# A bias added by TensorE instead of GpSimd in a pipelined delta-rule layer

## What was changed

The bias is kept as one row, four times side by side (1 x 512), beside a row of 128 ones. TensorE adds the product of the two to ps_h behind the add of w. GpSimd's add and the tile w1b go. The tile w1 gets two buffers, so that ScalarE writes w of segment s-3 into one while TensorE reads w of segment s-4 from the other; ScalarE now waits for the linear of two segments earlier. The load of the bias to all partitions becomes four loads of one row.

```diff
-        bias_b = sb("bias_b", [P, D])
+        bias_row, ones_row = sb("bias_row", [1, J, D]), sb("ones_row", [1, P])
-        w1 = sb("w1", [P, J, D])
+        w1 = [sb(f"w1{p}", [P, J, D]) for p in range(2)]
-        w1b = sb("w1b", [P, J, D])
 # loads
-                 (wsc[:], wscale.partition_broadcast(P)), (bias_b[:], bias.partition_broadcast(P))]
+                 (wsc[:], wscale.partition_broadcast(P))] + [
+                 (bias_row[:, j, :], bias.rearrange("(a d) -> a d", a=1)) for j in range(J)]
 # TensorE
+            pe.wait_ge(init_ok, 4)
...
                 if has(-4):
-                    pe.wait_ge(w1b_ok, s - 3)
+                    pe.wait_ge(w1_ok, s - 3)
                     wait(pe, h_ok, done(s))
                     wait(pe, yout_ok, s - 4)
-                    add(ps_h, w1b, True)
+                    add(ps_h, w1[par], True)
+                    mm(ps_h[:], ones_row[:], bias_row[:].rearrange("p j d -> p (j d)"), start=False, stop=False)
 # ScalarE
-                    wait(sc, w1b_ok, s - 3)
-                    tiles(ACT.Identity, w1, tok_z, scale_of=rs_z, bias_of=nmean_rs[:, 0:J]).then_inc(w1_ok, 1)
+                    wait(sc, lin_ok, s - 4)
+                    tiles(ACT.Identity, w1[1 - par], tok_z, scale_of=rs_z, bias_of=nmean_rs[:, 0:J]).then_inc(w1_ok, 1)
...
-                    activation(xs[:], w1[:].rearrange("p j d -> p (j d)"), ACT.Copy,
+                    activation(xs[:], w1[1 - par][:].rearrange("p j d -> p (j d)"), ACT.Copy,
 # GpSimd
-                if has(-4):
-                    n = s - 4
-                    pool.wait_ge(w1_ok, n + 1)
-                    wait(pool, lin_ok, n)
-                    tt(w1b[:], w1[:], bias_b[:].unsqueeze(1).broadcast_to([P, J, D]), ALU.add).then_inc(w1b_ok, 1)
-            every_iteration(pool, body, {3: lambda: pool.wait_ge(w_in, WEIGHTS)})
+            every_iteration(pool, body)
 # VectorE
+            V.memset(ones_row[:], 1.0).then_inc(init_ok, 1)
```

More of the change, by code:

```diff
@@ L212, in build @@
         exp_ok, quant_ok = sem("exp_ok"), sem("quant_ok")
-        xqtr_ok, xqT_ok, lin_ok, w1b_ok = (sem(n) for n in ("xqtr_ok", "xqT_ok", "lin_ok", "w1b_ok"))
+        xqtr_ok, xqT_ok, lin_ok = (sem(n) for n in ("xqtr_ok", "xqT_ok", "lin_ok"))
         rmean_ok, ssr_ok = sem("rmean_ok"), sem("ssr_ok")
@@ L515, in silu_gate @@
                     activation(gate[c % 2][:], from_gate[:], ACT.Silu).then_inc(silu_ok, 1)
-            sc.wait_ge(init_ok, 3)
+            sc.wait_ge(init_ok, 4)
             def silu_projection(n, i):
@@ L790, in scale_weights @@
                 V.tensor_tensor(w8part[2][:], w8t[:], w8part[1][:], ALU.subtract).then_inc(w_scaled, 1)
-            dve.wait_ge(init_ok, 3)
+            dve.wait_ge(init_ok, 4)
             def body(s, par, pair_of, has):
```

## The program it belongs to

```python
h = x + attn(x)                    # rmsnorm, q/k/v/beta, delta rule over 512 steps, @ Wo
y = rmsnorm(h)
h = h + silu(y @ Wg) * (y @ Wu) @ Wd
w = layernorm(x + h)
w_q = clip(w / input_scale, -448, 448).astype(float8_e4m3fn) * input_scale
lin = einsum("bsi,oi->bso", w_q, weight_fp8 * weight_scale) + bias
out = layernorm(w + lin)
```

## Where the time went without the edit

| | before |
|---|---|
| median of 3 runs | 701.77 us (701.28 to 703.10) |
| the profiled execution, its own time | 704.25 us |
| span of its trace | 702.5 us |
| mean granted TensorE clock | 0.901 |
| busy: TensorE / VectorE / ScalarE / GpSimd | 506.0 / 524.9 / 425.7 / 498.7 us |
| share of the span, by engine, in the chain that ended last | PE 39%, DVE 27%, ACT 11%, POOL 11%, issue 5%, SPq 3%, DMA 2% |

### Its profile

The page is one execution under the profiler, slowest core; times in us unless marked ns, Lnnn a source line. Parts: engine busy times, 40 slices in busy tenths (PEclk is TensorE's granted clock), DMA queues, the critical chain, the costliest instruction groups (busy, mean ns, idle before and its releaser), DMA issues.

```text
span 702.5 us, 8899 instructions
## 1 busy us (share of the span) xinstructions
PE 506.0 (72%) x2113; PEld 307.8 (44%) x2113; DVE 524.9 (75%) x1351; ACT 425.7 (61%) x1394; POOL 498.7 (71%) x348
## 2 busy tenths in 40 slices
PE   2604166888788888888888888897978787884821
PEld 1101134463545454545454545554545554543411
DVE  5028998988896989897979797979898999712142
ACT  4525043647467677768686858586867473656633
POOL 0062858584969898978898988979898995553530
PEclk9856596989899999999999999999999999997955
DMA  4562316342506071707171707061617111020001
GB/s 113 108 117 47 77 40 122 61 101 48 114 24 139 26 146 32 151 15 144 36 149 30 149 11 152 26 127 34 127 35 140 47 37 45 16 60 0 16 15 30
DMA packets 205716, 51.07 MB, mean 73 GB/s; under 512 B 163168, under 2 KB 205408, under 8 KB 205664
## 3 DMA queue, kind: packets, MB, share of 16 engines
q1 hardware_dynamic: 205664, 50.50, 34.1%
HBM read 27.93 MB, written 22.54 MB: 72 GB/s over the span
## 4 chain that ended last, share of the span: by engine, by line
PE 39%; DVE 27%; ACT 11%; POOL 11%; issue 5%; SPq 3%; DMA 2%; DVEq 0%; ACTq 0%; POOLq 0%
PE ps_p L343 14%; POOL qs_prod L728 8%; DVE states L871 6%; DVE outer_bank L862 5%; PE ps_g L358 5%; PE ps_g L359 4%; PE ps_z L375 4%; DVE ws_prod L855 4%; DVE scan_bank L860 3%; DVE act L889 2%; PE ps_x L358 2%; PE ps_p L359 2%; PE ps_p L371 2%; ACT sqT L539 2%; PE ps_x L390 2%
## 5 line engine op out<-in xcount | busy, mean ns | idle before, releaser
L343 PE MATMUL ps_p<-qs_prod,ident 128*128 128x256 f32 x512 | 135.1, 423 | 63.9 <-POOL qs_prod L728 51.3
L871 DVE TENSOR_TENSOR states<-states,outer_bank 128x128 f32<-128x128 f32 x512 | 145.2, 284 | 11.2
L728 POOL TENSOR_TENSOR qs_prod<-states,qn_rows 128x2048 f32<-128x2048 f32 x32 | 144.9, 4543 | 8.4 <-DVE states L871 8.4
L343 PEld LDWEIGHTS ps_p<-qs_prod,ident 128*128 128x128 f32 x512 | 106.1, 212 | 96.9 <-POOL qs_prod L728 51.3
L860 DVE TENSOR_REDUCE scan_bank<-ws_prod 128x64 f32<-128x576 f32 x128 | 97.0, 758 | 3.3
L855 DVE TENSOR_TENSOR ws_prod<-scan_bank,states 128x512 f32<-128x512 f32 x128 | 88.3, 690 | 4.9
L862 DVE TENSOR_TENSOR outer_bank<-scan_bank,kb_rows 128x512 f32<-128x512 f32 x128 | 88.9, 694 | 2.3
L720 POOL TENSOR_TENSOR act<-pool_gate,pool_up 128x512 f32<-128x512 f32 x32 | 40.4, 1273 | 69.2 <-ACT pool_up L512 67.8
L663 POOL TENSOR_TENSOR wu_rows<-raw,rs 128x512 f32<-128x512 f32 x16 | 23.2, 1452 | 74.0 <-DVE nmean_rs L823 71.9
L698 POOL TENSOR_TENSOR wu_rows<-wu_rows,solve_tmp 128x768 f32<-128x768 f32 (+2 forms) x48 | 63.7, 1326 | 3.8
L523 ACT ACTIVATE qkvT<-ps_x 128x512 f32<-128x512 f32 x32 | 18.9, 590 | 74.5 <-PE ps_x L371 71.4
(11 more groups left out here) (114 smaller groups left out, 1156.8 us busy)
## 6 DMA issues: line engine op xcount, KB each, us to landing
d_qkv<-qkvT SPq DMA_DIRECT2D x48, 256.0 KB, 4.7
raw<-d_qkv SPq DMA_DIRECT2D x32, 384.0 KB, 4.1
xa<-in_L_attn_hidden_states SPq DMA_DIRECT2D x64, 64.0 KB, 2.7
d_o<-o_lane SPq DMA_DIRECT2D x16, 256.0 KB, 2.2
xr<-in_L_attn_hidden_states SPq DMA_DIRECT2D x64, 64.0 KB, 2.2
oT<-d_o SPq DMA_DIRECT2D x16, 256.0 KB, 3.4
out<-yout SPq DMA_DIRECT2D x64, 64.0 KB, 3.0
d_stat<-ssT SPq DMA_DIRECT2D x32, 32.0 KB, 1.9
```

What stands on the lines that cost most here:

```text
L343: last = mm(ps_o, ident[:], qs_prod[half][:, k, :], start=(k == 0), stop=(k == DK - 1))
L728: tt(qs_prod[half][:].rearrange("p k (t s v) -> p t s v k", s=SL, v=DK), states[:, t0:t0 + HALF].rearrange("p t (s v k) -> p t s v k", s=S ...
L871: V.tensor_tensor(states[:, t0 + i, :], states[:, (t0 + i - 1) % T, :], outer[:, i, :], ALU.subtract).then_inc(scan_ok, 1)
```

## Expected

A ring through GpSimd, TensorE and ScalarE was taken to pace steady iterations at 34.9 us; the loss falls in the drain. 1.7 + 3.4 + 0.3 = 5.4 us gives 707.2, less clock and load gains 706.8 us, range 703.9 to 708.4.

## Timing with the edit

Slower: a run takes 1.2% more time than it did.

| | before | after |
|---|---|---|
| median | 702.37 us (701.28 to 703.10, 4 runs) | 710.92 us (710.23 to 711.20, 4 runs) |
| ratio | | 1.0122, 95% interval 1.0104 to 1.0139 |
| the profiled execution, its own time | 704.25 us | 711.20 us |
| span of its trace | 702.5 us | 709.5 us |
| mean granted TensorE clock | 0.901 | 0.901 |

The kernel got 8.55 us slower by the medians. The two traces differ by 7.0 us; the traced execution of the kernel before was itself 1.9 us above its median.

The account below looks back on a forecast made before the run.

Parts of the forecast that it names:

- GpSimd's 1.28 us would win nothing: Steady iterations: the removed add's 1.28 us stands ahead of GpSimd's idle 2.77 us waiting for ScalarE's pool_up, so nothing is won.
- the product fits into 1.83 us of TensorE's idle time: Steady iterations: the 0.86 us product precedes TensorE's idle 1.83 us before the read-out, fitting with about 1 us to spare.
- Each of the four passes of the drain costs 0.86 us at the high clock and 1.7 us at the low one: Drain chain: product between w and linear, two passes at high clock 1.7 us, two at low clock 3.4 us.
- A clock that rises earlier takes 0.4 us back: TensorE's clock rising a little earlier, with overlapped weight loads, lowers the forecast from 707.2 to 706.8 us.
- The last two scan iterations pass on 0.3 us: Last two scan stages, where VectorE's norm stands in the chain: may add about 0.3 us, an estimate.
- The strongest way to no slowdown: Drain: one-row product costs a quarter of 128 rows, drain grows 1.3 us, to 703.1 us; chance within 0.3%: 0.13.

## Afterwards

### Why the prediction was right in direction and short in size

The main cause of the 8.55 us (702.37 to 710.92) is the product's own time in the drain. The last 92 us of the program, behind GpSimd's last read-out, took 91.86 us before and 99.35 us after; with the product left out of the last four iterations they took 91.97 us, and with the product only in those four the kernel still took 711.13 us against 702.35. With no product anywhere, and no add on GpSimd either, it took 704.65 us, so the four products of the drain cost 711.13 - 704.65 = 6.5 us by the medians. A smaller part lies ahead of the drain: with the product left out of the last four iterations the kernel still took 706.64 us, 2.0 us more than without any product.

- *GpSimd's 1.28 us would win nothing, since it waits for ScalarE behind the place of the add.* Right. With the add gone and no product in its place the kernel took 704.65 us against 702.35, and a steady iteration in which the clock didn't fall stayed at 34.9 us. After the change the freed time was an idle stretch before the next preparation, most of it a wait for VectorE's norm (2.04 us), where the forecast had it in the wait for ScalarE.
- *In a steady iteration the product fits into 1.83 us of TensorE's idle time.* Right, though 0.68 us were left where the forecast had about 1: an iteration in which the clock didn't fall stayed at 34.9 us. Not foreseen was what the busier engine did to its clock. Ten iterations were compared, from GpSimd's read-out of segment 3 to that of segment 13. Before, in three of them the clock fell to its low level just after that idle time, and the read-out sums, which are on the path, took 5.41 us in place of 3.72. After, it fell in three too, but right behind the one-row product, during down, where 0.7 us of idle time took up part of it: such an iteration took 35.6 us in place of 36.6. In the first of the ten it fell behind 4.2 us of idle time in every kernel, and this iteration took 37.7 us before and 36.6 after; kernels with the product and without it lie at either figure, so these 1.2 us can't be laid to it. Together the ten iterations took 4.0 us less in the trace after the change.
- *Each of the four passes of the drain costs 0.86 us at the high clock and 1.7 us at the low one, taking one row to stream as slowly as 128 rows; 5.1 us.* This is the main step that failed, on the small side: the price was that of a product with 128 rows. A one-row product costs more than one of 128 rows: 1.05 + 0.11 us at the high clock and 2.00 + 0.12 us at the low one, where the second figure is what the linear behind it lost. The four passes cost 1.16 + 1.07 + 2.12 + 2.12 = 6.5 us (in the second, down behind it was 0.09 us shorter). With 128 rows the same passes cost 0.86, 0.77, 0.81 and 1.26, 3.7 us.
- *A clock that rises earlier takes 0.4 us back.* Wrong in sign for the one-row form. In the iteration where the last gate and up products start at the low clock, it rose later, and they took 1.0 us more; in the last two passes it stayed at 0.50 throughout. With the bias on all 128 rows the clock did rise in the last two passes, and the linear took 0.68 and 0.84 us where it had taken 1.29 before. The forecast holds in that one trace and not for the kernel that was changed.
- *The last two scan iterations pass on 0.3 us.* Too little by far. From the read-out of segment 13 to GpSimd's last one they passed on 2.9 us in the trace (32.10 to 34.51 us, 37.57 to 38.08 us). Of the first 2.4 us, 1.0 is VectorE's norm, which now idles 1.16 us for the squares that ScalarE takes of down's result, and down comes one product later than before; 1.4 is the gate and up products, which began at the low clock. The first of these iterations took between 31.9 and 38.0 us over all kernels, 34.0 without any product, so the clock's part can't be laid to the product.

In sum the forecast was 706.8 us in a range that ended at 708.4, and 710.9 was measured. The place of the loss was read rightly. Three terms were off to the same side in the traces: the product in the drain (5.1 us forecast, 6.5 measured), the clock there (0.4 us back forecast, 1.0 us lost) and the last two scan iterations (0.3 us forecast, 2.9 measured); the price of the product alone would have left the time within the range. The forecast had no term for the ten iterations, where the traces show 4.0 us less. The strongest way to no slowdown was that one row streams in a quarter of the time. The single records speak against it: 0.587 us at the shortest for one pass of the one-row product, 0.592 us for one of 128 rows.

A fall of the clock behind the idle time, in the timeline of TensorE before the change:

```profile
402.62 5.41 PE L343 MATMUL ps_p<-qs_prod,ident 128*128 128x256 f32 x16 [1.82 <-POOL qs_prod L728]
```

The norm's wait, in the timeline of VectorE in a steady iteration; the first line is of before, where the norm followed the scan without a wait, the other two are of after the change:

```profile
333.99 0.30 DVE L806 TENSOR_SCALAR scan_bank<-sumsq 128x136 f32<-128x136 f32 x1
...
331.71 0.76 DVE L858 TENSOR_REDUCE scan_bank<-ws_prod 128x64 f32<-128x576 f32 x1
333.34 0.30 DVE L804 TENSOR_SCALAR scan_bank<-sumsq 128x136 f32<-128x136 f32 x1 [0.88 <-ACT zz L496]
```

And a fall of the clock right behind the one-row product, in the timeline of TensorE after the change:

```profile
359.71 1.12 PE L476 MATMUL ps_h<-bias_row,ones_row 1*128 1x512 f32 x2
360.76 1.10 PE L397 MATMUL ps_h<-w8part,xqT 128*128 128x128 bf16 x12
361.66 5.20 PE L406 MATMUL ps_z<-wd,act 128*128 128x128 f32 x32
366.70 0.60 PE L333 MATMUL ps_x<-ident,xn 128*128 128x128 f32 x4
367.14 3.62 PE L343 MATMUL ps_p<-qs_prod,ident 128*128 128x256 f32 x16
```

Down (L406) takes 5.20 us in place of 3.79, and the read-out sums follow with no idle time. The granted clock of the stretch from 360.70 to 366.80 us was 0.72, and 1.00 in the 2.5 us before it, product included.

Two things stay open. With the add removed and no product in its place the kernel was 2.3 us slower by the medians though its trace was 0.9 us shorter. And in a second set of runs the changed kernel took 714.57 us against 699.69 (ratio 1.0209, 1.0152 to 1.0266), with lower mean clocks. The traced execution, of 712.72 us, had the same drain to 0.03 us and a span only 0.4 us longer; where the slower ones, of up to 716.59 us, lose the rest no trace shows.

### What to carry to other kernels

Moving work off an engine that waited anyway won nothing here, and where it goes has to be priced in each phase of the pipeline: the product was free in the steady iterations but stood in the chain four times in the drain, twice at the low clock. Price a product by a row of its own form and at the clock of the place where it will stand. If an operand has to be added on TensorE, a form with all 128 rows was the cheaper one here: 707.53 us against 710.92 with one row and 702.35 before, and 95.2 us of drain against 99.4.

### What the runs showed of the hardware

- A float32 product of one row by 512 columns took 1.05 us in the chain between two products of 128 rows, and the product behind it lost 0.11 us; with 128 rows on both sides, zero or not, it took 0.86 us and cost the next one nothing. At the low clock it was 2.00 against 1.71 us. The weight load of the one-row form took 0.184 us (median), that of the 128-row forms 0.189 to 0.190. The Trainium skill, "TensorE: Matmul & The Clock Gate", section "LDWEIGHTS (loading the stationary operand)", has the time of a load go by its columns and not by the rows of the contraction; the trace agrees. The extra is thus not in the length of the load, nor in a single pass (0.587 us at the shortest against 0.592). That it lies in the change from one form to the other fits this, and isn't shown by itself.
- TensorE's clock, 1.2 or 2.4 GHz, did not always rise where the engine was busy. Through each of the last two passes it was busy all but without a break (5.47 of 5.48 us after the change, 4.14 of 4.20 with the bias on all rows). It stayed at 0.50 with the one-row product; the mean clock was 0.53 and 0.52 with 128 rows of which 127 were zero, and 0.63 and 0.57 with the bias on all rows. The same page of the Trainium skill says, in its section "What's actually happening", that "the default state is throttled, and activity releases the throttle". In these passes the traces agree: where the clock rose, it was during the pass or at most 0.7 us behind its end. It rose in all four of these passes with 128 rows and in none of six with one row; with no product, it rose behind one pass of two in one trace and behind none in two others. Whether the rows, the values or the time at which a pass came decided this isn't shown.
- In the ten iterations from GpSimd's read-out of segment 3 to that of segment 13 the clock fell, once behind 4.2 us of idle time in every kernel, and beyond that in the read-out sums behind 1.8 to 2.0 us of idle time in the three kernels without a product there (before, none at all, and only in the last four iterations), and behind the product in those with one row. In both kernels with 128 rows no fall showed between 200 us and 540 us, and these ten iterations were the shortest of all, 350.65 and 351.23 us.
